# Three hand-overs reordered in a one-core Perceiver kernel: raw products, queries' product, fifth normalisation

**Profiler page.** The page is one execution under the profiler, slowest core; times in us unless marked ns, Lnnn a source line. Parts: engine busy times, 40 slices in busy tenths (PEclk is TensorE's granted clock), DMA queues, the critical chain, the costliest instruction groups (busy, mean ns, idle before and its releaser), DMA issues.

```text
span 193.3 us, 5422 instructions
## 1 busy us (share of the span) xinstructions
PE 180.0 (93%) x2240; PEld 117.4 (61%) x2240; DVE 133.7 (69%) x367; ACT 98.1 (51%) x205; POOL 26.2 (14%) x38
## 2 busy tenths in 40 slices
PE   7899999988999899899999999999998999979993
PEld 2456755334567696467777777857677746434372
DVE  1697457867783588899898989798982124755921
ACT  3245116574554463366757575665758732201940
POOL 2160013747525000000000000000000001201000
PEclk9999999999999999999999999999999999999999
DMA  6999999375998977769935379930000000000000
GB/s 206 413 334 290 331 438 429 107 231 198 228 406 272 224 194 201 206 162 414 222 96 172 84 202 380 417 119 3 0 5 3 0 3 0 0 0 3 0 0 7
DMA packets 15287, 33.83 MB, mean 175 GB/s; under 512 B 2064, under 2 KB 8528, under 8 KB 14481
## 3 DMA queue, kind: packets, MB, share of 16 engines
q1 hardware_dynamic: 15120, 33.37, 53.4%
q10 hardware_dynamic: 144, 0.13, 0.3%
HBM read 28.64 MB, written 4.85 MB: 173 GB/s over the span
## 4 chain that ended last, share of the span: by engine, by line
PE 66%; DVE 16%; issue 7%; ACT 6%; POOL 2%; DMA 2%; POOLq 0%; DVEq 0%; ACTq 0%
PE PS L742 12%; PE PS L726 11%; PE PS L697 11%; PE PS L470 4%; PE PS L475 4%; DVE mx L1345 3%; PE PS L528 3%; PE PS L882 2%; DMA first_sb<-first_dram 2%; DVE cols L1125 2%; ACT f L997 2%; PE PS L516 1%; POOL rstd L348 1%; ACT ctxN L1022 1%; PE PS L648 1%
## 5 line engine op out<-in xcount | busy, mean ns | idle before, releaser
L997 ACT ACTIVATE f<-PS 128x512 f32<-128x512 f32 (+1 forms) x104 | 52.3, 576 | 28.5 <-PE PS L726 27.6
L1345 DVE TENSOR_REDUCE mx<-PS 128x1 f32<-128x512 f32 (+1 forms) x104 | 62.5, 653 | 5.5 <-PE PS L697 4.2
L742 PE MATMUL PS<-f,v_ones 128*17 128x128 f32 x784 | 27.5, 274 | 0.1
L742 PEld LDWEIGHTS PS<-f,v_ones 128*17 128x17 f32 x784 | 20.2, 97 | 5.8 <-issue 3.1
L435 PE MATMUL PS<-zeros 128*128 128x512 bf16 x69 | 21.0, 405 | 1.1 <-POOL ones_row L360 1.1
L726 PE MATMUL PS<-q_stacked,k_parts 99*128 99x128 bf16 x196 | 18.9, 219 | 1.0 <-ACT f L997 1.0
L726 PE MATMUL PS<-q_stacked,ctxN 99*128 99x128 bf16 x196 | 19.5, 219 | 0.2 <-ACT f L997 0.2
L348 POOL TENSOR_TENSOR rstd<-vareps,first_sb 64x1 f32<-64x1 f32 x6 | 3.3, 545 | 116.0 <-DVE vareps L415 106.8
L697 PE MATMUL PS<-k_parts,q_stacked 96*128 96x512 bf16 (+1 forms) x52 | 18.8, 370 | 0.0
L697 PE MATMUL PS<-ctxN,q_stacked 96*128 96x512 bf16 (+1 forms) x52 | 18.0, 369 | 0.6 <-DVE mx L1345 0.2
L726 PEld LDWEIGHTS PS<-q_stacked,ctxN 99*128 99x128 bf16 x196 | 13.7, 97 | 6.1 <-issue 2.5
(11 more groups left out here) (290 smaller groups left out, 260.8 us busy)
## 6 DMA issues: line engine op xcount, KB each, us to landing
f<-f_dram SPq DMA_DIRECT2D x2, 2048.0 KB, 14.0
ctxT<-ctx_t_dram SPq DMA_DIRECT2D x5, 512.0 KB, 7.1
ctxN<-ctx_n_dram SPq DMA_DIRECT2D x5, 512.0 KB, 7.3
ctxT<-up_dram SPq DMA_DIRECT2D x2, 1024.0 KB, 7.7
scratch<-down_dram SPq DMA_DIRECT2D x2, 1024.0 KB, 9.4
k_rows<-k_parts SPq DMA_DIRECT2D x3, 640.0 KB, 6.2
k_parts<-k_rows SPq DMA_DIRECT2D x12, 144.0 KB
k_rows<-k_parts SPq DMA_DIRECT2D x3, 512.0 KB, 5.8
```

The lines of the kernel that those rows point to most:

```text
L742: mm = pe.matmul(PS[32 * i:32 * i + 17, 6 + hp % 2, 0:128], VX[:, 4 * g + i, hp, :], Pr[:, k % PROB_SLOTS, i * 128:i * 128 + 128], start=( ...
L997: ac.activation(Pr[:, k % PROB_SLOTS, 0:w], PS[:, MAX_BANKS + k % ST_BANKS, 0:w], ACT.Exp).then_inc(ready("probs"), 1)
L1345: ve.tensor_reduce(mx1[:, b, n:n + 1], PS[:, k % MAX_BANKS, 0:w], X, ALU.max).then_inc(ready("part_max"), 1)
```

**Timings so far.**

| | before |
|---|---|
| median of three runs | 195.55 us |
| profiled execution, its own time | 195.09 us |
| span of the profiled execution | 193.3 us |
| TensorE (PE) busy | 180.0 us, 93% |
| VectorE (DVE) busy | 133.7 us, 69% |
| ScalarE (ACT) busy | 98.1 us, 51% |
| GpSimd (POOL) busy | 26.2 us, 14% |
| chain that ended last | PE 66%, DVE 16%, issue 7%, ACT 6%, POOL 2%, DMA 2% |

**Reference program.**

```python
x = x + _L0_xattn_ref(_layernorm(x), ctx_1024, ...)
x = x + _L0_attn_ref(_layernorm(x), ...)
x = x + _L0_ffn_ref(_layernorm(x), controller, f1, bias, f2)
x = x + _L1_xattn_ref(_layernorm(x), ctx_1024, Wq, Wkv, Wo, rel_bias)
x = x + _L1_attn_ref(_layernorm(x), w_aq, w_ak, w_av, w_ao)
x = x + _L1_ffn_ref(_layernorm(x), ...)

def _layernorm(x, axis=-1, eps=1e-05):
    m = jnp.mean(x, axis=axis, keepdims=True)
    v = jnp.var(x, axis=axis, keepdims=True)
    return (x - m) / jnp.sqrt(v + eps)

# third block
perm = (logits == jnp.max(logits, axis=-3, keepdims=True)).astype(x.dtype)
dispatched = jnp.einsum('bgtd,bgtes->bgesd', grouped, perm)
inner = jax.nn.relu(jnp.einsum('bgesd,desf->bgesf', dispatched, f1) + bias)
intermediate = jnp.einsum('bgesf,esfd->bgesd', inner, f2)
out = jnp.einsum('bgesd,bgtes->bgtd', intermediate, perm)

# fifth block
q = jnp.einsum('btm,mhd->bthd', x, w_aq)
k = jnp.einsum('btm,mhd->bthd', x, w_ak)
v = jnp.einsum('btm,mhd->bthd', x, w_av)
q = _rope(q)
k = _rope(k)
s = jnp.einsum('bihd,bjhd->bhij', q, k) / D_HEAD
```

**Patch.** In the expert block VectorE copies the first half of the raw products (`c_raw`) before it takes the remainder of slot b7, and makes the four group copies (`c_pg`) only behind the inner activations; TensorE transposes the group copies behind the second product instead of before it. At the start of the fourth block, value unit d0 goes behind the queries' product, one dummy matmul takes its place, and the dummy behind d1 goes. In the fifth block `centre` stands in for `normalise`: the rows are transposed unscaled, TensorE spreads the scale onto 128 partitions (`spread_scale`, used twice now), VectorE copies it to a column, and it is a factor of the rotation's multiplications and of the copy of the value product.

```diff
+            def spread_scale(norms):
+                pe.wait_ge(ready("ln_rstd"), norms)
+                for half in range(2):
+                    mm = pe.matmul(PS[64 * half:64 * half + 64, 7, 128:129], fi("ident", T)[:, 0:T], rstd[:, :], start=True, stop=True)
+                mm.then_inc(ready("rstd_ps"), 1)
...
                 if v == 0:
                     fill("c4")
-            pe.wait_ge(ready("perm_groups"), 4)
-            for w in range(2):
-                mm = pe.transpose(PS[:, 2, w * T:w * T + T], c_pg[:, w, :], fi("ident", T)[:, 0:T])
-            mm.then_inc(ready("pm_ps"), 1)
             fill("c5")
...
             mm.then_inc(ready("inter_ps"), 1)
+            pe.wait_ge(ready("perm_groups"), 4)
+            for w in range(2):
+                mm = pe.transpose(PS[:, 2, w * T:w * T + T], c_pg[:, w, :], fi("ident", T)[:, 0:T])
+            mm.then_inc(ready("pm_ps"), 1)
             fill("c6")
...
             transpose_xn(pe, 3)
-            fill("d0")
+            keep_clock(1, 0)
             pe.wait_ge(ready("xnT"), 4)
             pe.matmul(PS[:, 0, 0:T], we("wq1"), xnT[:, 0, :], start=True, stop=True).then_inc(ready("q1_ps"), 1)
+            fill("d0")
             fill("d1")
-            keep_clock(1, 7)
...
                 mm.then_inc(ready("qk1_ps"), 1)
+                if n == 0:
+                    spread_scale(5)
...
             ac.wait_ge(ready("vw_ps"), 1)
-            ac.activation(e_vw, PS[:, 2, :], ACT.Copy).then_inc(ready("vw"), 1)
+            ac.wait_ge(ready("rope1_mul"), 1)
+            ac.activation(e_vw, PS[:, 2, :], ACT.Copy, scale=col[:, 44:45]).then_inc(ready("vw"), 1)
...
-            fill("b7")
-            ve.wait_ge(ready("c_zeros"), 2)
-            ve.wait_ge(ready("perm"), 1)
-            for g in range(2):
...
             ve.wait_ge(ready("inner_ps"), 1)
             ve.tensor_copy(c_raw[:, 0:512], PS[:, 0, :]).then_inc(ready("raw0"), 1)
+            fill("b7")
             for v in range(2):
...
-            ve.wait_ge(ready("pm_ps"), 1)
-            ve.tensor_copy(c_pm, PS[:, 2, 0:2 * T].rearrange("p (w t) -> p w t", w=2)).then_inc(ready("pm"), 1)
+            ve.wait_ge(ready("c_zeros"), 2)
+            ve.wait_ge(ready("perm"), 1)
+            for g in range(2):
...
             fill("c5")
             ve.wait_ge(ready("inter_ps"), 1)
             ve.tensor_copy(c_y, PS[:, 3, 0:256]).then_inc(ready("inter"), 1)
+            ve.wait_ge(ready("pm_ps"), 1)
+            ve.tensor_copy(c_pm, PS[:, 2, 0:2 * T].rearrange("p (w t) -> p w t", w=2)).then_inc(ready("pm"), 1)
...
-            normalise(ve, 4)
+            centre(ve, 4)
+            ve.wait_ge(ready("rstd_ps"), 1)
+            ve.tensor_copy(col[:, 44:45], PS[:, 7, 128:129]).then_inc(chain, one())
+            settle()
...
-                ve.tensor_tensor(out=e_t1[...], in0=PS[:, n, :], in1=bcast(co("cos1"), H1), op=ALU.mult)
+                ve.scalar_tensor_tensor(out=e_t1[...], in0=PS[:, n, :], scalar=col[:, 44:45],
+                                        in1=bcast(co("cos1"), H1), op0=ALU.mult, op1=ALU.mult)
...
-                    ve.tensor_tensor(out=t2[:, hs, a, :], in0=qkp[:, :, 1 - a, :], in1=bcast(co("sin1"), 4), op=ALU.mult)
+                    ve.scalar_tensor_tensor(out=t2[:, hs, a, :], in0=qkp[:, :, 1 - a, :], scalar=col[:, 44:45],
+                                            in1=bcast(co("sin1"), 4), op0=ALU.mult, op1=ALU.mult)
```

More of the change, by code:

```diff
@@ L862, in _ @@
             pe.wait_ge(ready("xnT"), 6)
[L863 to L866, removed]
+            spread_scale(6)
             pe.wait_ge(ready("moe_in"), 80)
@@ L1289, in _ @@
                                         in1=bcast(co("emask"), 4), op0=ALU.max, op1=ALU.mult).then_inc(ready("inner"), 1)
-            ve.wait_ge(ready("pm_ps"), 1)
-            ve.tensor_copy(c_pm, PS[:, 2, 0:2 * T].rearrange("p (w t) -> p w t", w=2)).then_inc(ready("pm"), 1)
+            ve.wait_ge(ready("c_zeros"), 2)
+            ve.wait_ge(ready("perm"), 1)
+            for g in range(2):
+                r = slice(g * GROUP, g * GROUP + GROUP)
+                for w in range(2):
+                    ve.tensor_copy(c_pg[r, w, :].rearrange("p (b l e g) -> p g b l e", b=4, l=4, g=2)[:, g],
+                                   c_perm[r, w * 64:w * 64 + 64].rearrange("p (l b e) -> p b l e", l=4, b=4)).then_inc(ready("perm_groups"), 1)
             fill("c5")
@@ L1380, in _ @@
                 hs = slice(4 * n, 4 * n + 4)
-                ve.tensor_tensor(out=e_t1[:, n * 512:n * 512 + 512].rearrange("p (h c) -> p h c", c=T),
-                                 in0=PS[:, n, :].rearrange("p (h c) -> p h c", c=T), in1=bcast(co("cos1"), H1), op=ALU.mult)\
+                ve.scalar_tensor_tensor(out=e_t1[:, n * 512:n * 512 + 512].rearrange("p (h c) -> p h c", c=T),
+                                        in0=PS[:, n, :].rearrange("p (h c) -> p h c", c=T), scalar=col[:, 44:45],
+                                        in1=bcast(co("cos1"), H1), op0=ALU.mult, op1=ALU.mult)\
                     .then_inc(ready("rope1_mul"), 1)
@@ L1385, in _ @@
                 for a in range(2):
-                    ve.tensor_tensor(out=t2[:, hs, a, :], in0=qkp[:, :, 1 - a, :], in1=bcast(co("sin1"), 4), op=ALU.mult)\
+                    ve.scalar_tensor_tensor(out=t2[:, hs, a, :], in0=qkp[:, :, 1 - a, :], scalar=col[:, 44:45],
+                                            in1=bcast(co("sin1"), 4), op0=ALU.mult, op1=ALU.mult)\
                         .then_inc(ready("rope1_mul"), 1)
@@ L1413, in _ @@
             centre(ve, 5)
-            ve.wait_ge(ready("rstd_ps"), 1)
+            ve.wait_ge(ready("rstd_ps"), 2)
             ve.tensor_copy(f_rs[:, 0:1], PS[:, 7, 128:129]).then_inc(ready("rstd_both"), 1)
```

**Predicted.** The kernel was taken as one long chain, mostly carried by TensorE, where the hand-over ending last counts. Gains of 0.1, 0.25 and 0.0 us sum to 0.35 of 195.55: 195.2 us, range 194.7 to 195.7.

**After the run.** About level: a run takes 0.32% more time than it did.

The change makes the kernel slower: 195.83 us against 195.37 us (medians of 22 runs each), a ratio of 1.0032 with a 95% interval of 1.0017 to 1.0047, which is 0.63 us (0.33 to 0.92 us). The profiled execution after the change took 195.89 us, its span is 194.1 us; before it was 195.09 us and 193.3 us. Medians here are over all executions and ratios over the undisturbed (fast) ones alone, so the two need not agree in their last digits.

A forecast was written before the change was run, and what follows sets the result against it.

The forecast's parts named there:

- Fifth block: Fifth normalisation: centring alone lets the transpose move up 0.29 us, against spread 0.28 and copy 0.16; rotation starts about unchanged, 0.0 us.
- The longer multiplications: Fifth block's rotation: with a scalar operand it takes longer on its six pieces; named without a size, only as a risk.
- the sentence on the other side: Strongest case for slower: spread and copy wholly behind the product, longer rotation, remainder delaying second bias unit; 195.9 us, slower 0.08.
- partly under the tail of the product: Fifth block: the scale's two spreading matmuls (0.28 us) and one-column copy (0.16) ahead of the rotation would be partly hidden.
- The earlier transpose: Fifth block: without the wait for GpSimd's power, the transpose moves up only by the 0.29 us its weight load idles.
- Expert block: Expert block: copying the raw products earlier removes TensorE's 0.14 us wait; counted as a gain of 0.1 us.
- has the same work in another order: Expert block: behind the raw products' turn, TensorE's work up to the block's last product is only reordered.
- moving the group transposes removes nothing: Expert block: putting the group transposes behind the second product was expected to take nothing off TensorE's work.
- the 0.31 us of idle ahead of the f2 product: Expert block: this 0.31 idle was expected to stay, since no result ends it.
- Queries' product: Start of fourth block: value unit delays the product to 63.72, rows ready at 63.57; a dummy instead gains 0.25 us.

**Why the prediction was wrong.**

The main cause of the slower time is the fifth block: from the fourth block's residual addition to the fifth's it takes 15.09 us instead of 14.54, with all edits and with the fifth block's edits alone. The expert block adds 0.39 us in the profiled execution, of which 0.33 is a pause that was longer there; the queries' product brings nothing. The forecast was 195.2 us; the kernel takes 195.83 us against 195.37, a ratio of 1.0032 (1.0017 to 1.0047).

**Fifth block, forecast 0.0 us, measured +0.55.** Three terms of the sum were off.

- The longer multiplications were left out of the sum, so put at nothing, and stood only in the sentence on the other side. They are 0.31 of the 0.55. With nothing changed but a column of ones as scalar operand in the six multiplications, the rotation takes 3.77 us instead of 3.46, as it does after the change. VectorE runs them back to back, so every one of them counts.
- The forecast had the spread of the scale and its copy "partly under the tail of the product". Nearly all of their 0.44 us lies behind it: the spread starts at 163.80, 1.01 us after the product's start, the copy at 164.12, the rotation at 164.32. From the product's start to the rotation it is 1.53 us instead of 1.12, so 0.41 more. With the spread moved ahead of the product, the block takes 14.84 us.
- The earlier transpose was put at 0.29 us, the idle of its weight load; it came 0.16 us earlier (1.88 us behind the residual addition instead of 2.04), as the value-output products held TensorE. Less this 0.16, the 0.41 is the 0.25 us by which the rotation starts later, counted from the residual addition; with the 0.31 of the multiplications that is the 0.55.

**Expert block, forecast -0.1 us, measured +0.39 in the profiled execution.** That the raw copy frees the transposes of the raw products was right: they start at 53.81 instead of 54.05. The step that failed is that TensorE "has the same work in another order" up to the block's last product, so that "moving the group transposes removes nothing". TensorE's work is not all that the block's second product (f2) waits for: it also needs VectorE's inner activations, the relu of the first product. Counted from the copy of the permutation, with which the block's stretch begins, these end at 6.51 to 6.53 us in all eight executions, with the edits or without. The edits bring the bias unit ahead of f2 0.28 us forward on that count, but f2's first weight load only 0.16 (6.75 to 6.59), to 0.07 us behind the activations. So work taken away ahead of f2 was worth no more than this 0.16, while the two transposes cost their 0.27 us in full behind f2, on the chain. With the block's edits alone and a dummy matmul of 0.22 us in the old place, f2 began no later and the block took 10.42 us instead of 10.40. Leaving the transposes out at the new place shortened the part behind the product by 0.12 us, and there VectorE's copies became the next to end.

Why the activations do not come earlier is not shown. They begin 0.17 us sooner on the same count (55.71 instead of 55.95 in the trace), but the first of the eight then takes 0.60 us instead of 0.43. In all eight executions it ends 0.04 to 0.06 us behind the subtraction that GpSimd runs beside it, which the edits do not move.

The other step that failed was that the 0.31 us of idle ahead of the f2 product stays: in the profiled execution after the change it is 0.64. It is a pause at a fixed place of TensorE's instructions, and its length changes from one execution to the next: none to 0.31 us in four executions with the block as before, 0.29, 0.30 and 0.64 us with the edits, 1.36 in the run without the transposes. Less the pause, the block took 9.98 to 10.05 us as before and 10.10 to 10.12 in three with the edits. So the edits themselves cost 0.05 to 0.14 us. The pause was never below 0.29 us in the four executions with them, but four and four executions do not fix its mean. With the expert block's edits alone the kernel took 196.01 us against 195.49, a ratio of 1.0027 (1.0003 to 1.0051).

The pauses of 0.31, 0.64 and 1.36 us end 2.4 to 2.5 us after a 16 KB transfer on the instruction queue begins, and the longest goes with the latest transfer; that they are waits for code was not tried by itself. The Trainium skill, "Runtime: NRT & Kernel Launch", section "Instruction fetch mechanics", says that each engine's instructions come in blocks of 16 KiB by a DMA queue of their own, and calls the cost of crossing a block's boundary "mostly hidden". The size agrees with the trace (17 transfers, 0.28 MB). If the pauses are such crossings, the cost was not hidden here, with up to 1.36 us; no run shows that they are.

**Queries' product, forecast -0.25 us, measured 0.** The prediction took the product's start at 63.72 against rows that were there at 63.57 for a delay by the value unit. These two times are 0.15 us apart, so the 0.25 of the sum was more than they could give. The weights were loaded at 63.63, right behind the copy, with the value unit still running; VectorE used the product 0.53 us after the copy's end. With the value unit behind the product it is 0.53 us as well, and the stretch to the first score matmul is 5.77 us against 5.76. The value unit was ahead of the product in the queue, but not in its way.

**The sentence on the other side** named the spread behind the product and the longer rotation, and gave 195.9 us. For the fifth block that is what happened, with 0.25 and 0.31 us. For the expert block it named a remainder that holds up the bias unit; the unit came 0.28 us earlier all the same, and the loss lay elsewhere, so that 195.9 is so near the measured time is in part luck. It took 8% for what was the case.

**What to carry to other kernels.**

Moving a piece of work from ahead of a wait to behind it is not neutral: ahead, it costs only what the other operand of that wait does not cover, and behind, it costs its whole length. Before a piece is moved, list every operand of the next step and when each is there. When a scale is taken off one operation and put onto later ones, count each of the later ones at its own price and ask when its operand is there; here one wait of GpSimd's was traded for six longer multiplications in a row and two more hand-overs. A product that follows another in the queue is only late if it starts later than its operand, and the start of its weight load tells that better than the start of its matmul.

**What the runs showed of the hardware.**

- A multiplication by a tensor with a further scalar column as operand took about 0.06 us more than the one without, at both sizes: 0.75 against 0.69 us for 128x512 from PSUM, 0.87 against 0.74 us for two of 128x256.
- The first of VectorE's eight inner activations ended 0.04 to 0.06 us behind a subtraction of GpSimd's that ran beside it, in all eight executions, whether it took 0.42 to 0.43 us (four executions) or 0.60 to 0.61 (the four with the expert block's edits); the others took about 0.18 us. That the one waits for the other was not tried by itself.
- TensorE's stream paused at one place of its instructions, for 0 to 1.36 us in eight executions, while the 16 DMA engines were about fully busy (queue q1 at 100% from 54 to 58 us). With one weight load and one matmul more ahead of it, it lay behind two weight loads of the product instead of three. The runs of one kernel are spread by about as much: 195.47 to 196.93 us after the change.
